# Scan stage: separate banks for the first chunk's products, two products moved to VectorE, one more shared unit per chunk

### What does this kernel compute?

```python
xz = x @ W_in.T
xc, z = jnp.split(xz, 2, axis=-1)
xc = silu(conv1d_4_taps(xc))
dbc = xc @ W_xproj.T                    # dt (16), B (16), C (16)
delta = jax.nn.softplus(dlt @ W_dt.T + b_dt)
deltaA = jnp.exp(delta[..., None] * A)
deltaBx = delta[..., None] * Bm[:, :, None, :] * xc[..., None]
def step(h, inp):
    dA, dBx, c = inp
    h = dA * h + dBx
    return (h, jnp.einsum('bdn,bn->bd', h, c))
y = ys.swapaxes(0, 1) + xc * D
y = y * silu(z)
```

### What was edited?

For chunk 0 the four x projections, the B/C projection and the dt projections go to different banks, and so do not wait for the bank before to be read. Also for chunk 0, DVE makes `u` of the first half and `dBx` of unit 0, which POOL made, and ACT takes B after the softplus. In every chunk the SiLU of z's second half moves from place 22 to 16, behind the one of x there, under one table load. The shared units become five, at 18, 20, 22, 24 and 26; in a shared unit PE issues the next unit's front work ahead of its wait for POOL's product.

```diff
-    SILU_X_AT, SILU_Z1_AT, SILU_Z0_AT = (14, 16), 22, 1
+    SILU_X0_AT, SILU_Z1_AT, SILU_Z0_AT = 14, 16, 1
-    SHARED_AT = (18, 20, 25, 27)
+    SHARED_AT = (18, 20, 22, 24, 26)
+        def bank(kind, k, j=0):
+            if k == 0 and kind == "x" and j:
+                return ps_a[:, j - 1, :]
+            if k == 0 and kind == "xp":
+                return ps_y[:, 0, :]
+            if k == 0 and kind == "dt" and j % 2 == 0:
+                return ps_y[:, 1, :]
+            return ps_f[:, :]
...
             def dt_proj(k, d):
-                freed(use_of("dt", k, d))
-                nc.tensor.matmul(ps_f[:, :], w_dt[:, d * P:(d + 1) * P], dt_in[:, :],
+                freed(use_of("dt", k, d) - int(k == 0 and d > 0))
+                nc.tensor.matmul(bank("dt", k, d), w_dt[:, d * P:(d + 1) * P], dt_in[:, :],
...
# PE, ahead of the units (in_proj with a bank given does not wait for `freed`)
+            for j in range(DB):
+                in_proj(use_of("x", 0, j), 0, j, bank("x", 0, j))
...
+            dt_proj(0, 0)
+            for d in range(DB):
+                if d + 1 < DB:
+                    dt_proj(0, d + 1)
+                if d == 0:
+                    pe.wait_ge(sel_ready.sem, 2)
+                    spread_c(0)
+                spread_b(0, d)
...
# PE, the units (front(q) is the front work of unit q, as it was in the loop)
             for q in range(UNITS):
+                if not (q and shared(q - 1)):
+                    front(q)
                 if shared(q):
                     pe.wait_ge(c_taken.sem, shared_no[q])
                 else:
                     pe.wait_ge(hc_done.sem, q + 1 - shared_no[q])
                 if q + 1 < UNITS:
                     spread_c(q + 1)
+                if q % STEPS in SKIP_AT:
+                    skip_input(q)
                 if shared(q):
+                    front(q + 1)
                     pe.wait_ge(hc_shared.sem, shared_no[q])
                 sum_states(q)
...
# ACT, ahead of the units
                     evac_dt(0, d)
-                    take_b(0, d)
                 for part in range(3):
                     softplus(0, hv, part)
+                for n in range(hv * DH, (hv + 1) * DH):
+                    take_b(0, n)
...
# ACT, the units
                 if v == SILU_Z1_AT:
+                    if k < CHUNKS:
+                        silu_x(k, 1)
                     silu_z(c, 1)
                     exp_tables()
...
# POOL, ahead of the units
-            make_u(0, 0)
-            drive(0)
+            pool.wait_ge(first_drive.sem, 1)
+            pool.sem_inc(dbx_done.sem)
             drive(1)
...
# DVE, ahead of the units
             make_delta(0, 0)
+            dve.wait_ge(delta_ready.sem, delta_ready.at(0, 1))
+            dve.wait_ge(xc_ready.sem, xc_ready.at(0, 1))
+            nc.vector.tensor_tensor(u[:, 0:DH, :], delta[:, 0, 0:DH, :], xc[:, 0, 0:DH, :], ALU.mult).then_inc(u_ready.sem, 1)
+            dve.wait_ge(u_ready.sem, u_ready.at(0, 1))
+            dve.wait_ge(b_taken.sem, b_taken.at(0, 1))
+            nc.vector.tensor_tensor(dBx[:, 0, :, :], u[:, 0:DH, :], b_all[:, 0:1, :].to_broadcast((P, DH, TC)),
+                                    ALU.mult).then_inc(first_drive.sem, 1)
+            dve.wait_ge(first_drive.sem, 1)
```

More of the change, by code:

```diff
@@ L136, in mamba @@
         u_ready = tally("u_ready", HALVES)
+        first_drive = tally("first_drive")
         b_ready = tally("b_ready", NST)
@@ L206, in freed, with in_proj @@
                     pe.wait_ge(front_ev.sem, use)
-            def in_proj(use, k, part):
-                freed(use)
+            def in_proj(use, k, part, to=None):
+                if to is None:
+                    freed(use)
                 for kd in range(KD):
-                    last = nc.tensor.matmul(ps_f[:, :], w_in[:, kd, part * P:(part + 1) * P], xt[:, k % 2, kd, :],
+                    last = nc.tensor.matmul(ps_f[:, :] if to is None else to, w_in[:, kd, part * P:(part + 1) * P], xt[:, k % 2, kd, :],
                                             start=kd == 0, stop=kd == KD - 1)
@@ L215, in x_proj @@
             def x_proj(k, hv):
-                if hv == 0:
+                if hv == 0 and k:
                     freed(use_of("xp", k))
@@ L219, in x_proj @@
                 for d in range(hv * DH, (hv + 1) * DH):
-                    last = nc.tensor.matmul(ps_f[0:PARTS, :], w_xp[:, d, :], xc[:, k % 2, d, :],
+                    last = nc.tensor.matmul(bank("xp", k)[0:PARTS, :], w_xp[:, d, :], xc[:, k % 2, d, :],
                                             start=d == 0, stop=d == DB - 1)
@@ L248, in sum_states, with skip_input, front @@
                 last.then_inc(reduce_done.sem, 1)
[L249 to L271, removed]
+            def skip_input(q):
+                c, hv, _ = parts_of(q)
+                for i in range(DH):
+                    d = hv * DH + i
+                    nc.tensor.matmul(ps_y[:, i, :], skip[:, d, :], xc[:, c % 2, d, :], start=False, stop=False)
+            def front(q):
                 c, hv, n = parts_of(q)
@@ L293, in _ @@
                         in_proj(use_of("z0", k, j), k, DB + j)
+            pe.wait_ge(front_ld.sem, 32)
+            pe.wait_ge(xt_ld[0].sem, 16)
+            for j in range(DB):
+                in_proj(use_of("x", 0, j), 0, j, bank("x", 0, j))
+            pe.wait_ge(zeroed.sem, 2)
+            pe.wait_ge(consts.sem, 16 * CONSTS)
+            for hv in range(HALVES):
+                x_proj(0, hv)
+            dt_proj(0, 0)
[6 more added lines that the diff above has]
+                spread_b(0, d)
+            for j in range(DH):
+                in_proj(use_of("z0", 0, j), 0, DB + j)
+            pe.wait_ge(skip_ready.sem, DB)
+            for q in range(UNITS):
+                if not (q and shared(q - 1)):
+                    front(q)
                 if shared(q):
@@ L312, in evac_x @@
                     act.wait_ge(halo_done.sem, halo_done.at(k - 1))
-                nc.scalar.activation(xraw[:, j, TAPS - 1:], ps_f[:, :], ACT.Copy).then_inc(front_ev.sem, 1)
+                nc.scalar.activation(xraw[:, j, TAPS - 1:], bank("x", k, j), ACT.Copy).then_inc(front_ev.sem, 1)
             def evac_xp(k):
                 act.wait_ge(front_ps.sem, use_of("xp", k) + 1)
-                nc.scalar.activation(dt_in[:, :], ps_f[0:RANK, :], ACT.Copy)
-                nc.scalar.activation(dbc[:, k % 2, :], ps_f[0:PARTS, :], ACT.Copy).then_inc(high_done.sem, 1)
+                nc.scalar.activation(dt_in[:, :], bank("xp", k)[0:RANK, :], ACT.Copy)
+                nc.scalar.activation(dbc[:, k % 2, :], bank("xp", k)[0:PARTS, :], ACT.Copy).then_inc(high_done.sem, 1)
             def evac_dt(k, d):
                 act.wait_ge(front_ps.sem, use_of("dt", k, d) + 1)
-                nc.scalar.activation(delta[:, k % 2, d, :], ps_f[:, :], ACT.Identity,
+                nc.scalar.activation(delta[:, k % 2, d, :], bank("dt", k, d), ACT.Identity,
                                      bias=dt_bias[:, d:d + 1]).then_inc(front_ev.sem, 1)
@@ L454, in _ @@
                             tap(k, i // 2, 2 * (i % 2) + t)
-                    if v in SILU_X_AT:
-                        silu_x(k, SILU_X_AT.index(v))
+                    if v == SILU_X0_AT:
+                        silu_x(k, 0)
                         exp_tables()
@@ L545, in low_parts @@
                 dve.wait_ge(high_done.sem, high_done.at(k))
-                nc.vector.tensor_tensor(dbc[LOW:PARTS, k % 2, :], ps_f[LOW:PARTS, :], dbc[LOW:PARTS, k % 2, :].bitcast(F32),
+                nc.vector.tensor_tensor(dbc[LOW:PARTS, k % 2, :], bank("xp", k)[LOW:PARTS, :], dbc[LOW:PARTS, k % 2, :].bitcast(F32),
                                         ALU.subtract).then_inc(front_ev.sem, 1)
```

### What does the profiler show before the change?

The page is one execution under the profiler, slowest core; times in us unless marked ns, Lnnn a source line. Parts: engine busy times, 40 slices in busy tenths (PEclk is TensorE's granted clock), DMA queues, the critical chain, the costliest instruction groups (busy, mean ns, idle before and its releaser), DMA issues. The chain is left out here.

```text
span 4971.7 us, 84772 instructions
## 1 busy us (share of the span) xinstructions
PE 4323.5 (87%) x20410; PEld 3046.1 (61%) x20411; DVE 3653.6 (73%) x7618; ACT 2851.4 (57%) x6641; POOL 1878.8 (38%) x1552
## 2 busy tenths in 40 slices
PE   7888888779999879999999999999986649999970
PEld 2333333346776448888888888888875537777740
DVE  6999999956666668888888888888865533333348
ACT  6777777512222018888888888888863314444420
POOL 5888888710000012122121212122127743333347
PEclk8999999989999989999999999999998869999985
DMA  1000000021111561212121212112135545545558
GB/s 43 13 13 13 13 13 9 9 80 37 36 34 36 173 174 26 50 27 50 28 58 26 51 26 54 51 33 51 26 104 190 174 129 157 157 147 160 152 172 298
DMA packets 329082, 384.69 MB, mean 77 GB/s; under 512 B 124209, under 2 KB 263337, under 8 KB 323003
## 3 DMA queue, kind: packets, MB, share of 16 engines
q1 hardware_dynamic: 255931, 265.05, 18.0%
q0 software_dynamic: 26112, 73.44, 4.2%
q10 hardware_dynamic: 46944, 45.16, 3.3%
HBM read 230.26 MB, written 153.24 MB: 77 GB/s over the span
## 5 line engine op out<-in xcount | busy, mean ns | idle before, releaser
L1580 DVE TENSOR_TENSOR probsT<-ps_t,probsT 128x512 fp32r<-128x512 f32 (+3 forms) x1280 | 780.0, 609 | 139.5 <-ACT probsT L1520 118.9
L1520 ACT ACTIVATE probsT<-ps_t 128x512 fp32r<-128x512 f32 (+3 forms) x1280 | 686.5, 536 | 258.2 <-PE ps_t L1368 234.8
L1512 ACT ACTIVATE probs<-ps_s,negm 128x512 f32<-128x512 f32 (+3 forms) x1297 | 812.1, 626 | 28.8 <-DVE negm L1573 27.7
L1355 PE MATMUL ps_s<-kbuf,qbuf 128*128 (+1 forms) x2602 | 769.3, 380 | 61.9 <-ACT probs L1512 34.1
L1380 PE MATMUL ps_o<-probsT,vbuf 128*128 128x512 f32 (+3 forms) x2560 | 815.1, 402 | 6.8 <-ACT folding L1526 6.3
L1560 DVE TENSOR_REDUCE pmax<-ps_s 128x1 f32<-128x512 f32 (+3 forms) x1301 | 778.6, 601 | 48.9 <-PE ps_s L1355 25.2
L1368 PE MATMUL ps_t<-idn,probs 128*128 128x128 f32 x4352 | 695.0, 275 | 13.8 <-DVE probsT L1580 13.8
L471 POOL TENSOR_TENSOR dBx<-u,b_all 128x1024 f32<-128x1024 f32 x256 | 610.2, 2394 | 99.8 <-DVE h L570 83.9
L1368 PEld LDWEIGHTS ps_t<-idn,probs 128*128 128x128 f32 x4352 | 517.4, 142 | 134.9 <-DVE probsT L1580 41.0
L1463 POOL CAST qbuf<-qstage 128x512 fp32r<-128x512 f32 x132 | 81.0, 614 | 1275.1 <-DMA qstage<-q_scr 749.2
L1355 PEld LDWEIGHTS ps_s<-kbuf,qbuf 128*128 128x128 f32 x2602 | 445.8, 190 | 181.3 <-issue 68.3
(11 more groups left out here) (258 smaller groups left out, 7458.0 us busy)
## 6 DMA issues: line engine op xcount, KB each, us to landing
xr<-xs ACTq DMA_DIRECT2D x294, 136.0 KB, 2.2
parts<-y SPq DMA_DIRECT2D x36, 1024.0 KB, 5.2
qstage<-q_scr SPq DMA_DIRECT2D x528, 64.0 KB, 2.0
w_gu<-W_guT SPq DMA_DIRECT2D x64, 384.0 KB, 3.7
q_scr<-rot SPq DMA_DIRECT2D x64, 256.0 KB, 2.9
attn<-ostage SPq DMA_DIRECT2D x128, 128.0 KB, 2.0
at<-attn SPq DMA_DIRECT2D x32, 512.0 KB, 3.9
w_d<-W_downT SPq DMA_DIRECT2D x64, 192.0 KB, 3.8
```

The lines of the kernel that those rows point to most:

```text
L1355: last = nc.tensor.matmul(ps_s[:, u % RING, 0:w], qbuf[:, BAND * s + j, :], kbuf[:, bass.ds(kslot, 1), part, c * CW:c * CW + w], start=par ...
L1512: nc.scalar.activation(probs[:, k, at:at + n, :], ps_s[:, u % RING, 0:n * P], ACT.Exp, bias=negm[:, tile, :], accum_out=sums[:, s, j, c:c ...
L1520: nc.scalar.activation(probsT[:, g % SLOTS, 0, lo:], ps_t[:, t % 2, lo:], ACT.Copy).then_inc(high_t.sem, 1)
L1580: nc.vector.tensor_tensor(probsT[:, g % SLOTS, 1, lo:], ps_t[:, t % 2, lo:], probsT[:, g % SLOTS, 0, lo:].bitcast(F32), ALU.subtract).then ...
```

### How fast was the old version?

| what | value |
|---|---|
| median of 3 runs | 4966.33 us (4965.31 to 4975.89) |
| the profiled execution's own time | 4973.83 us |
| its span | 4971.7 us |
| busy over the span: PE, DVE, ACT, POOL | 4323.5, 3653.6, 2851.4, 1878.8 us |
| first scan of the scan stage starts at | 51.27 us |
| stretch 410 to 530 us, busy: PE, DVE, ACT, POOL | 98.94, 116.47, 91.30, 106.76 us of 120 |

### Faster or slower?

Run time stayed within half a per cent, up by 0.15%.

| | kernel before | changed kernel |
|---|---|---|
| median of 42 runs each | 4975.59 us (4959.39 to 4986.95) | 4982.62 us (4971.23 to 4988.98) |
| ratio to before, 95% interval | 1 | 1.0015 (1.001 to 1.002) |
| the profiled execution's own time | 4973.83 us | 4990.04 us |
| its span | 4971.7 us | 4988.3 us |
| last gate of the scan stage (`yg`) starts at | 1011.8 us | 1030.5 us |

The forecast was a gain of 15 us; 7 us were lost. The two profiled executions lie further apart than the medians, 16.2 us; 18.7 us of difference are there by the end of the scan stage, so that stage holds all of it. Read what follows for the mechanism, and the medians for its price.

A forecast was written before the change was run, and what follows sets the result against it. VectorE was taken to bound the scan stage (116.47 of 120 us busy). From 4966.3 us, less 4.5 at the start, less 12 in seven chunks, plus 1 in the last: about 4951 us, range 4938 to 4963.

The forecast's parts named there:

- the alternate shared units: Steady state: GpSimd needs 7.05 us for two units, VectorE 5.9; estimated 1.5 us of new wait a chunk.
- The fifth shared unit: Steady state: one more shared unit takes 1.22 us a chunk off VectorE; part of 12 us net over seven chunks.
- Front work inside PE's wait: Steady state: removes most of waits such as 2.40 us before hc; waits for ps_c are 19.8 us in the stage.
- The start: Start of the scan stage: first scan from 51.27 to about 46 us, about 1 us given back, 4.5 us gained.
- The last chunk: End of the scan stage: no front work there, so 2 us lost; 1 us less in the sum.
- The strongest way to the other side: Five shared units: GpSimd sets the pace, PE's clock falls, 1.5 us more a chunk, start's gain used up; 4974 us.

### Why was the prediction wrong?

**The main cause: one VectorE instruction was held up by GpSimd's run of products.** A chunk has 32 units at places 0 to 31, and in a shared unit GpSimd makes the product `hc` in VectorE's place. With five shared units at places 18 to 26, VectorE issues `delta` (the last step of the next chunk's softplus, `max(delta, 0) + sp`) at place 27 while GpSimd is at the start of one `hc`, with two `dBx` to follow without a pause, and waits out all three: 7.45 to 7.54 us in place of 1.56 to 1.64, in seven chunks, 52.3 us instead of 11.1. With the shared units put back to 18, 20, 25 and 27, and everything else of the change kept, `delta` took 1.6 us again and the kernel took 4956.9 us against 4982.6. The fifth unit with its places so cost 24 to 26 us of time, and 31.1 us of stage in the traces; the long `delta` are the one large term against it, 41.1 us, of which 9.7 us fewer products `hc` give some back. With all five shared units kept and GpSimd's halo copy (12 values a partition, carried from one chunk to the next) moved between its product `hc` and its next `dBx`, `delta` took 2.9 us in five chunks and the kernel 4964.4 us. In the other two chunks a fill with zeros stood in the copy's place and `delta` stayed at 7.5 us; with a copy there too, `delta` took 2.2 to 3.0 us in all seven and the kernel 4959.2 us.

**The step that failed.** It was the estimate that the alternate shared units bring 1.5 us of new wait a chunk. It compared GpSimd's 7.05 us for two units with VectorE's 5.9 us and looked only at who waits for whose result. It even counted one `delta` as slack that hides GpSimd's lag. The waits that it meant came to 1.0 us a chunk (5.2 and 2.9 us before scans that wait for GpSimd's `hc`, over eight chunks), about as estimated. The cost lay in an instruction that waited for no result of GpSimd's at all, and which the sum had at its old duration: 7.48 us instead of 1.57, 5.9 us in each of seven chunks. Behind the first scan 11 us were to be gained; in the traces the stage lost 26 us there. The trace of the kernel before had the sign of it: `delta` took 1.23 us at the start and 1.57 us at place 27, and GpSimd's next product 3.32 us instead of 2.35. At the start of the stage too, three of VectorE's tap products with both inputs in SBUF took 3.83 us beside two GpSimd casts, and 2.33 us elsewhere; in the changed kernel, which starts them earlier, 5.49 us. Here the instruction with two durations was the one that took turns, and moving the neighbour's work moved the turns.

Of the two rules that the Trainium skill gives on this, in "SBUF — State Buffer", section "Who interferes with whom", the first is that a VectorE instruction with two SBUF inputs contends with a GpSimd instruction that reads SBUF, and not with one that only writes it. On this the traces agree: `delta` reads `delta` and `sp` and was held up, `hc` on VectorE reads `ps_c` from PSUM and took 1.22 us beside all of GpSimd's work, and the fill with zeros, which reads nothing, ran in 0.10 to 0.15 us while VectorE was waiting or at work. The second is that issue order decides who blocks; for VectorE's two-port modes the section adds that whoever issues first has the shared pair for the whole instruction. Here issue order is not enough: VectorE's `delta` was issued ahead of two of the three products and waited for them too.

**The fifth shared unit takes 1.22 us a chunk off VectorE: right.** Products on VectorE fell from 273.4 to 263.5 us. But it bought nothing even without the long waits: five units with the copy between took 4959.2 us, four units 4956.9, each against the kernel before of its own runs a ratio of 0.9973 and 0.997, the same within the intervals.

**Front work inside PE's wait removes waits for `ps_c`: right, and larger than I said.** VectorE's waits for C, spread by PE into `ps_c`, were 21.0 and 24.6 us in two traces of the kernel before, 10.4 us with the change at four shared units and 5.6 us in the changed kernel. The whole change but for the four old shared units took 4956.9 us, the start's change alone 4977.1, and the stage ended 16.3 us earlier; the waits for `ps_c` fell by the same 16.4 us, from 26.8 to 10.4. The two differ in PE's order and in the place of a SiLU; these weren't parted, and the waits point to the order.

Much of these waits sits in a few half chunks (16 units, from one `yg` to the next), in which TensorE's granted clock is low. In the kernel before, the halves that began at 592.3 and 713.6 us carried 5.5 and 3.9 us of the waits, ran at a mean granted clock of 0.89 and 0.92 (parts of them at the lower level, 1.2 GHz) and took 61.4 and 62.3 us between the gates; the quickest halves of the same kind took 59.2 us, with 0.97 and 1.4 us of waits. With PE's new order and four shared units no half behind the first gate lay below 0.94 or had over 1.9 us of these waits. Whether the waits bring the low clock or the low clock the waits, no run parts.

**The start (separate banks, first products on VectorE, B behind the softplus): the mechanism was right at the first scan and the size at the end was not.** `u` and the first `dBx` took 1.23 us each on VectorE, as forecast. The first scan came 7.6 us earlier (4.1 in the run of the start's change alone against the second trace of before), where I had 5.3. But the second unit is then delayed: its scan waits 2.5 us for ACT's `ps_a`, where it waited for nothing, and its product 2.8 us for `ps_c`, where it waited 0.4 and 1.0 us in the two traces of before. I had put the loss at 1 us, and to B behind the softplus; which of ACT's moved steps makes it was not tested. The product of unit 1 started at 59.11 us with the start's change alone and at 60.77 and 58.99 us in the two traces of before. Not all was gone there: in the six traces with the new start the first gate comes at 111.8 to 113.9 us, in the two of before at 116.3 and 114.2. Yet the start's change alone took 4977.1 us against 4974.2, no difference beyond the interval, which leaves room for a gain of 2 us at most: the 4.5 us are not there, and what was left of them at the first gate is gone at the last, 1015.7 us against 1011.8 and 1012.2.

**The last chunk.** It was to lose 2 us and gain 1.2, 1 us net; its second half took 56.5 us between the gates, against 55.4 and 55.9 in the two traces of before. That is about right, but hardly clear of the difference between the two.

**The strongest way to the other side** had the right sign and place, the row of shared units, but a wrong cause: GpSimd sets the pace and PE, kept waiting, is at the lower clock. Its size, 8 us above the kernel before, is close to the measured 7 us by luck: the cost that it named was 1.5 us a chunk, the one that came 5.9 us. VectorE's waits for PE's `ps_c` fell in the changed kernel. PE's mean granted clock did fall slightly (0.97 against 0.99 between 236 and 356 us), and PE stood idle for 4.83 us behind VectorE's long `delta`.

**The level.** The forecast of 4951 us started from a median of three runs, 4966.3 us; the median of 42 is 4975.6. So 9 of the 32 us by which the forecast missed the measured time are the starting point, and 22 the change.

**Open.** Of the 18.7 us by which the stage is longer in the traces, some 2 us stay unassigned: first scan -7.6, `delta` +38.8, products -9.9, waits for `ps_c` -15.4, for GpSimd's `hc` +8.1, for ACT's `ps_a` +1.6 and, behind the first scan, for ACT's `sp` +1.3, together 16.9. The profiled executions differ by 16.2 us and the medians by 7.0; the kernel before scatters over 27.6 us from run to run, four shared units with PE's new order over 6.4 us in seven runs. That its waits for `ps_c` are what scatters fits the traces, but wasn't measured run by run. Nor is it settled what marks the boundaries at which GpSimd lets VectorE in: ahead of the copy, and in the kernel before ahead of `hc`, it did; between `hc` and `dBx`, between two `dBx`, and past the fill with zeros it did not.

### What carries over to other kernels?

Before moving work from VectorE to GpSimd, list the instructions left on VectorE that read both inputs from SBUF, look in the trace for the same shape with two durations, and see what GpSimd will be doing at each of them. Here the number of products moved mattered less than whether they formed an unbroken run at that moment: with the same five, the kernel took 4982.6 us or 4959.2 us. And a gain that is measured at the first scan is not yet one at the second: follow it to the next point at which all engines meet.

### What did the runs show of the hardware that was not expected?

- A VectorE instruction with both inputs in SBUF (`delta`, 1.2 us alone) waited through three back-to-back GpSimd products, not only through the one that was running: 7.48 us. Once in, it holds GpSimd up in turn: the copy of 0.2 us took 1.19 us.
- One small GpSimd copy between the products opened the gap (7.48 to 2.87 us), at a cost of about 1 us of GpSimd's time; a fill with zeros at the same place did not (7.50 us), and the same zeros copied from a tile did (2.17 to 2.97 us).
- The wait shows as busy time of VectorE (117.11 of 120 us), not as idle time. The durations of one form show it: 1198, 1225 and 7544 ns as minimum, median and maximum of the 16 `delta`.
